# Splitting the down product of a mixture-of-experts kernel into three rounded terms, with weights split ahead of time

## The diff under test

Each expert's `w1` and `w3` are split once into high and low parts: 32 jobs spread over the attention tiles load a matrix, split it on ScalarE and VectorE, and store both parts (1 MB) in DRAM. In the slots these parts are loaded and used as they are, so that only `w2` is still split in each slot. The hidden values are split as well (`hidden_lo`), and the down product becomes 12 rounded matmuls of 256 columns. The load of a new expert is now 1 MB of `w1` parts, 0.5 MB of `w2` and 1 MB of `w3` parts; the ring holds four experts, and the load's guard follows its size. The split of `w2` moves to the end of the slot's order on ScalarE and VectorE.

```diff
...
-    WB = 8
+    WB = 4
+    MH = KB * HID
+    JOBS = 2 * NE
...
+        early = ExitStack()
+        stg = sb("stg", [P, 2, 2, MH], F32R, early)
+        early.close()
...
-        wup = sb("wup", [P, 2, 2, 2, KB * HID], F32R, fs)
-        wexp = sb("wexp", [P, WB, 3, KB * HID], F32, fs)
+        wup = sb("wup", [P, 2, 2, MH], F32R, fs)
...
+        wexp = sb("wexp", [P, WB, 4, MH], F32R, fs)
+        wraw = sb("wraw", [P, WB, MH], F32, fs)
...
-        hidT = sb("hidT", [P, HB, P], F32, fs)
+        hidT = sb("hidT", [P, 2, HB * P], F32R, fs)
...
+        split_d = nc.dram_tensor("split_weights", (NE, 2, P, 2 * MH), F32, kind="Internal").ap()
...
+        W1, W3 = 0, 2
+
+        def jobs(i):
+
+            at_tile = lambda k: max(k - 2, 0) * JOBS // (T - 3)
+            return range(at_tile(i), at_tile(i + 1)) if i < T - 1 else range(0)
...
@@ -364,6 +389,22 @@
...
+            def stage(j):
+                u = j % 2
+                if j < 2:
+                    sp.wait_ge(s_wtr, 13)
+                else:
+                    sp.wait_ge(s_jst[u], (j // 2) * 16)
+                sp.dma_start(stg[:, u, 1, :].bitcast(F32), (w1v, w3v)[j % 2][j // 2]).then_inc(s_win[u], 16)
+
+            def keep(j):
+                sp.wait_ge(s_jlo, j + 1)
+                sp.dma_start(split_d[j // 2, j % 2], stg[:, j % 2, :, :].rearrange("p k f -> p (k f)").bitcast(F32)).then_inc(
+                    s_jst[j % 2], 16)
+
...
+                for j in jobs(i - 1):
+                    keep(j)
+                for j in jobs(i):
+                    stage(j)
...
                 sp.wait_ge(s_mm, T * CPT)
+                for u in range(2):
+                    sp.wait_ge(s_jst[u], (JOBS // 2) * 16)
                 for k in range(KEPT):
-                    for n, wv in enumerate((w1v, w2v, w3v)):
-                        sp.dma_start(wexp[:, k, n, :], wv[k]).then_inc(s_w0[k], 16)
+                    sp.dma_start(wexp[:, k, W1:W1 + 2, :].rearrange("p k f -> p (k f)").bitcast(F32), split_d[k, 0]).then_inc(s_w0[k], 16)
+                    sp.dma_start(wraw[:, k, :], w2v[k]).then_inc(s_w0[k], 16)
+                    sp.dma_start(wexp[:, k, W3:W3 + 2, :].rearrange("p k f -> p (k f)").bitcast(F32), split_d[k, 1]).then_inc(s_w0[k], 16)
...
@@ -400,16 +445,14 @@
                 if st == SLOTS:
                     return
                 e, new, b = (table(sp, k, s) for k in (EXPERT, NEW, BUF))
-                waits = []
-                if st is None or st >= GR:
-                    waits.append((s_whi, s * 2 + (1 - 2 * GR)))
                 if st is None or st >= WB:
-                    waits.append((s_fy, s - (WB - 1)))
-                if waits:
-                    wait_apart(sp, *waits)
-                for n, wv in enumerate((w1v, w2v, w3v)):
-                    sp.dma_start(wexp[:, one(b), n, :].rearrange("p o f -> p (o f)"),
-                                 wv[one(e), :, :].rearrange("o p f -> (o p) f"), cond=new == 1).then_inc(s_w[r], 16)
+                    wait_apart(sp, (s_fy, s - (WB - 1)))
+                sp.dma_start(wexp[:, one(b), W1:W1 + 2, :].rearrange("p o k f -> p (o k f)").bitcast(F32),
+                             split_d[one(e), 0].rearrange("o p f -> (o p) f"), cond=new == 1).then_inc(s_w[r], 16)
+                sp.dma_start(raw(b),
+                             w2v[one(e), :, :].rearrange("o p f -> (o p) f"), cond=new == 1).then_inc(s_w[r], 16)
+                sp.dma_start(wexp[:, one(b), W3:W3 + 2, :].rearrange("p o k f -> p (o k f)").bitcast(F32),
+                             split_d[one(e), 1].rearrange("o p f -> (o p) f"), cond=new == 1).then_inc(s_w[r], 16)
...
+            def staged_hi(j):
+                u = j % 2
+                act.wait_ge(s_win[u], (j // 2) * 16 + 16)
+                if j < 2:
+                    act.wait_ge(s_wtr, 13)
+                else:
+                    act.wait_ge(s_jst[u], (j // 2) * 16)
+                act_copy(stg[:, u, 0, :], stg[:, u, 1, :].bitcast(F32)).then_inc(s_jhi, 1)
...
+                    if c >= 6:
+                        for j in jobs(i):
+                            if c == 6 + j - jobs(i)[0]:
+                                staged_hi(j)
...
-            def split_hi(s, r, m, st, b, n):
+            def split_hi(s, r, m, st, b):
...
                     waits.append((s_w[r], m * 48 + 48))
                 if st is None or st >= 2:
-                    waits.append((s_fh, s * 2 + (n - 3)))
-                if waits:
-                    wait_apart(act, *waits)
-                act_copy(wup[:, r % 2, n, 0, :], matrix(b, n)).then_inc(s_whi, 1)
-
-            for n in range(2):
-                split_hi(0, 0, 0, 0, 0, n)
+                    waits.append((s_fh, s * 2 - 2))
+                wait_apart(act, *waits)
+                act_copy(wup[:, r % 2, 0, :], raw(b)).then_inc(s_whi, 1)
...
@@ -785,16 +838,14 @@
                 if st is None or st >= 1:
                     act.wait_ge(s_fm, s)
                 nc.scalar.activation(sil[:, :], rzb[:, :], ACT.Silu).then_inc(s_fs, 1)
-                if two_on:
-                    split_hi(*ahead, b, 0)
                 if st is None or st + 1 < SLOTS:
                     copy_slot_xT(s + 1, (r + 1) % GR, None if st is None else st + 1)
-                if two_on:
-                    split_hi(*ahead, b, 1)
                 act.wait_ge(s_fth, s + 1)
                 if st is None or st >= 1:
                     act.wait_ge(s_fy, s)
-                act_copy(hidT[:, :, :].rearrange("p k m -> p (k m)"), tp2[:, :]).then_inc(s_fte, 1)
+                act_copy(hidT[:, 0, :], tp2[:, :]).then_inc(s_fte, 1)
+                if two_on:
+                    split_hi(*ahead, b)
...
+
+            def staged_lo(j):
+                u = j % 2
+                dve.wait_ge(s_jhi, j + 1)
+                V_.tensor_tensor(stg[:, u, 1, :], stg[:, u, 1, :].bitcast(F32), stg[:, u, 0, :].bitcast(F32),
+                                 ALU.subtract).then_inc(s_jlo, 1)
...
+                for j in jobs(i):
+                    staged_lo(j)
...
-            def split_lo(s, r, b, n):
-
-                wait_apart(dve, (s_whi, s * 2 + (n + 1)))
-                V_.tensor_tensor(wup[:, r % 2, n, 1, :], matrix(b, n),
-                                 wup[:, r % 2, n, 0, :].bitcast(F32), ALU.subtract).then_inc(s_wlo, 1)
+            def split_lo(s, r, b):
+
+                wait_apart(dve, (s_whi, s + 1))
+                V_.tensor_tensor(wup[:, r % 2, 1, :], raw(b),
+                                 wup[:, r % 2, 0, :].bitcast(F32), ALU.subtract).then_inc(s_wlo, 1)
+
+            def hidden_lo(s):
+                dve.wait_ge(s_fte, s + 1)
+                V_.tensor_tensor(hidT[:, 1, :], tp2[:, :], hidT[:, 0, :].bitcast(F32), ALU.subtract).then_inc(s_ftl, 1)
...
@@ -1168,9 +1229,6 @@
                     V_.tensor_tensor(hid[:, :], nb[:, :], sil[:, :], ALU.mult).then_inc(s_fm, 1)
                 if st is None or st + 1 < SLOTS:
                     tokens_lo(s + 1, (r + 1) % GR, st)
-                if two_on:
-                    for n in range(2):
-                        split_lo(s + 2, (r + 2) % GR, b, n)
                 if st is None or st >= 1:
                     v = (r - 1) % WR
                     dve.wait_ge(s_fy, s)
@@ -1190,6 +1248,9 @@
                     link(V_.tensor_scalar(lanew[:, w, 1:2], xg[:, r, F + 3:F + 4], e, xg[:, r, F + 1:F + 2],
                                           ALU.is_equal, ALU.mult))
                     V_.tensor_tensor(lanew[:, w, 0:1], lanew[:, w, 0:1], lanew[:, w, 1:2], ALU.add).then_inc(s_lw, 1)
+                    hidden_lo(s)
+                if two_on:
+                    split_lo(s + 2, (r + 2) % GR, b)
...
@@ -1446,36 +1507,44 @@
             def slot(s, r, m, st):
                 here = st is None or st < SLOTS
                 if here:
+                    b0 = table(pe, BUF, s)
+                    waits = []
+                    if st is not None and st < KEPT:
+                        waits.append((s_w0[st], 48))
+                    if st != 0:
+                        waits.append((s_w[r], m * 48 + 48))
+                    wait_apart(pe, *waits)
                     pe.wait_ge(s_fxl, s + 1)
                     for n, acc in enumerate((rzb, nb)):
                         if st is None or st >= 1:
                             pe.wait_ge((s_fs, s_fm)[n], s)
-                        pe.wait_ge(s_wlo, s * 2 + (n + 1))
-
+                        if n == 1:
+                            pe.wait_ge(s_wlo, s + 1)
                         terms = [(k, a, b) for k in range(KB) for a, b in ((0, 0), (1, 0), (0, 1))]
                         for k, a, b in terms:
-                            ins = mm(acc[:, 0:HID], xT[:, r % WR, a, k * P:(k + 1) * P],
-                                     wup[:, r % 2, n, b, k * HID:(k + 1) * HID], start=(k, a, b) == terms[0],
+                            lo, hi = k * HID, (k + 1) * HID
```

(67 more changed lines are left out.)

## The computation

```python
x = x + gnn(layernorm(x), adj, ...)          # dense 4096 x 4096 attention, GRU update
h = layernorm(x)
top_probs, top_idx = top_k(softmax(h @ gate_w + gate_b), 2)
h1 = einsum('bsd,edh->bseh', h, w1)          # w1, w2: 16 x 256 x 512
h2 = einsum('bsd,edh->bseh', h, w2)
hidden = silu(h1) * h2
expert_out = einsum('bseh,eho->bseo', hidden, w3)   # w3: 16 x 512 x 256
out = x + sum over the two chosen experts of weight * expert_out
```

## The kernel as it stood

| | before |
|---|---|
| median of 3 runs | 1200.93 us (1194.07 to 1204.47) |
| profiled execution, its own time | 1192.29 us |
| span of the profile | 1190.4 us |
| PE busy | 1125.0 us (95%) |
| DVE busy | 970.5 us (82%) |
| ACT busy | 808.3 us (68%) |
| mean granted clock of TensorE | 0.979 |

### Profiler output for the unedited kernel

How to read it: one execution, slowest core, us unless ns; L and a number is a source line. 1 busy time by engine, 2 the same in 40 slices (tenths; PEclk the granted TensorE clock), 3 DMA queues, 4 the chain that set the end, 5 groups by cost and what they waited for, 6 DMA issues and landing times.

```text
span 1190.4 us, 26079 instructions
## 1 busy us (share of the span) xinstructions
PE 1125.0 (95%) x7573; PEld 1033.0 (87%) x7574; DVE 970.5 (82%) x2389; ACT 808.3 (68%) x1197; POOL 576.1 (48%) x537
## 2 busy tenths in 40 slices
PE   5889999999999999999999995299999999999997
PEld 3688999999999999999999994188888888888886
DVE  6757888888888988888888876488888888888884
ACT  4878777777777777777777751266666666666663
POOL 3424354545455454545454312446565556565553
PEclk8999999999999999999999998599999999999999
DMA  8545565565646465555556414133534555525430
GB/s 258 61 49 63 67 68 77 65 74 67 81 63 84 65 76 72 71 76 66 73 70 76 64 14 133 44 87 51 145 56 102 148 136 137 140 49 151 101 45 1
DMA packets 64004, 98.99 MB, mean 83 GB/s; under 512 B 11703, under 2 KB 38328, under 8 KB 63906
## 3 DMA queue, kind: packets, MB, share of 16 engines
q0 software_dynamic: 35824, 52.58, 35.3%
q1 hardware_dynamic: 28082, 45.19, 13.1%
HBM read 216.36 MB, written 19.10 MB: 198 GB/s over the span
## 4 chain that ended last, share of the span: by engine, by line
PE 91%; DVE 3%; DMA 2%; ACT 1%; issue 1%; POOL 1%; POOLq 0%; SPq 0%; DVEq 0%
PE bank L1457 19%; PE bank L1200 17%; PE bank L1471 11%; PE bank L1304 10%; PE bank L1305 10%; PE bank L1303 10%; PE bank L1329 8%; PE bank L1334 4%; PE bank L1233 1%; PE bank L1355 1%; PE bank L1221 1%; DMA scr<-in_L_gnn_a 1%; ACT V L556 1%; DMA lists<-expert_lists,list_row 0%; DMA expert_lists<-tok,posi 0%
## 5 line engine op out<-in xcount | busy, mean ns | idle before, releaser
L1303 PE MATMUL bank<-V,pc 128*128 128x258 f32 x1024 | 310.5, 303 | 0.6 <-DVE pc L876 0.6
L1304 PE MATMUL bank<-V,pc 128*128 128x258 f32 x1024 | 291.3, 285 | 0.0
L1305 PE MATMUL bank<-V,pc 128*128 128x258 f32 x1024 | 288.9, 282 | 0.0
L531 ACT ACTIVATE pc<-bank 128x512 fp32r<-128x512 f32 x256 | 153.1, 598 | 135.4 <-PE bank L1200 130.3
L1457 PE MATMUL bank<-wup,xT 128*128 128x512 f32 x948 | 241.1, 403 | 0.9 <-DVE xT L1108 0.9
L876 DVE TENSOR_TENSOR pc<-bank,pc 128x512 fp32r<-128x512 f32 x256 | 176.3, 689 | 60.0 <-ACT pc L531 56.4
L505 POOL DMA_INDIRECT out<-ysc,cidx x79 | 136.7, 1730 | 161.6 <-DMA out<-ysc,cidx 71.3
L1457 PEld LDWEIGHTS bank<-wup,xT 128*128 128x128 f32 x948 | 174.6, 191 | 36.2 <-DVE xT L1108 1.3
L421 POOL MEMSET adjb<- 128x1024 bf16 x128 | 152.3, 1190 | 103.5 <-DVE dmx L860 103.2
L1305 PEld LDWEIGHTS bank<-V,pc 128*128 128x128 f32 x1024 | 195.6, 191 | 0.0
L1304 PEld LDWEIGHTS bank<-V,pc 128*128 128x128 f32 x1024 | 195.4, 191 | 0.0
(11 more groups left out here) (162 smaller groups left out, 1687.9 us busy)
## 6 DMA issues: line engine op xcount, KB each, us to landing
wexp<-in_L_ffn_w SPq DMA_DIRECT2D x243, 512.0 KB, 8.0
adjb<-in_adj POOLq DMA_DIRECT2D x128, 256.0 KB, 6.1
token_rows<-xrow SPq DMA_DIRECT2D x32, 130.0 KB, 5.2
E<-in_x SPq DMA_DIRECT2D x8, 512.0 KB, 9.1
xin<-in_x SPq DMA_DIRECT2D x32, 128.0 KB, 5.0
out<-xin SPq DMA_DIRECT2D x32, 128.0 KB, 4.6
xg<-token_rows,gidx POOLq DMA_INDIRECT x79, 3.6
out<-ysc,cidx POOLq DMA_INDIRECT x79
```

The source lines that it names most:

```text
L531: act_copy = lambda o, i: nc.scalar.activation(o, i, ACT.Copy)
L1303: mm(acc[:, 0:VW], hi, V[:, j, 0, :], start=j == 0, stop=False)
L1304: mm(acc[:, 0:VW], hi, V[:, j, 1, :], start=False, stop=False)
L1305: ins = mm(acc[:, 0:VW], lo, V[:, j, 0, :], start=False, stop=j == T - 1)
```

## Timing with the edit

The edit cost 4.4% of the run time.

| | before | after |
|---|---|---|
| median | 1200.38 us (1194.07 to 1204.47) | 1252.4 us (1251.25 to 1255.66) |
| ratio | | 1.0438, 95% interval [1.0392, 1.0484] |
| span of the profile | 1190.4 us | 1250.1 us |
| PE / DVE / ACT busy | 1125.0 / 970.5 / 808.3 us | 1138.3 / 969.2 / 754.5 us |
| mean granted clock of TensorE | 0.979 | 0.96 |

The change makes the kernel 52 us slower. From the page of after: the busy line, the granted clock in 40 slices, and the chain of waits by engine and by line.

The account below looks back on a forecast made before the run. The prediction took TensorE to bound both stages, with expert loads coming onto the path after the change. Its sum was 1201 - 21 + 5 + 49 = 1234, so about 1230 us, range 1184 to 1258.

Parts of the forecast that it names:

- loads come onto the path, at 3.5 us for each of 14: In the slots, loads for 14 of 16 experts take longer than the 6.9 us available without loss, costing 49 us.
- The load's length, forecast at 9 to 12 us: Transfer of one new expert's 2.5 MB in the slots, expected to take 9 to 12 us.
- The gain of 21 us, 0.27 a slot, from the new down product: In 79 slots, twelve matmuls of 0.116 us make 1.39 us in place of 1.66, saving 21 us in all.
- The 5 us allowed for the split jobs in the attention tiles: The 32 split jobs on ScalarE and VectorE mostly fit into idle time in the attention tiles; 5 us allowed.
- The rival, no load waited for and 1182 us: Longer rows let split parts land within 7 us, no load is waited for, 1182 us; faster by over 1%: 0.23.
- the forecast's sum of 1234 us: Whole kernel: 1201 less 21 for the down product, plus 5 for split jobs, plus 49 for loads.

## Review

### Why the prediction was right, and where its sum was off

The main cause of the slowdown is the wait for expert weights that the ring of four brings. ScalarE waits 62.1 us in 14 waits for weights, TensorE stands 44.0 us in the slots where it stood for none before, and the lower clock after the long waits costs an estimated 23 us more. The time moved the way that was forecast and for the reason that was forecast, but by 52 us in place of 33. With the same ring and the same loads, but `w2` loaded first so that the split waits for it alone, the kernel took 1219.3 us in place of 1252.4; with a ring of six it took 1218.3.

- **That loads come onto the path, at 3.5 us for each of 14: right, and a little high in size.** TensorE stood 38.5 us in 13 waits for the hidden product, 3.0 us each. The mechanism was the one forecast: load after the down product four slots back, split at the end of ScalarE's slot, its rest on VectorE and the hidden product behind it. The load's length, forecast at 9 to 12 us, was 9.8 us from issue to split in the one load followed through the timeline. Halving the ring in the kernel of before, with nothing else changed, cost 80 us: the lead matters even with the old size of 1.5 MB. With the ring of four and loads of 1.5 MB, the low parts of `w1` and `w3` left out of them, the changed kernel took 1229.1 us, so the larger load is about half of the standing (20.5 us in place of 38.5).
- **What the sum left out: the clock.** It counted the standing time alone. In one load TensorE stood 3.30 us, and then its granted clock was 0.50 for more than 5 us of solid work: six up products took 2.92 us in place of 1.64. The clock fell to 0.50 after each of the twelve waits of 2.6 to 4.1 us, and over the slots this is about 23 us, half as much again as the standing. The Trainium skill, in "TensorE: Matmul & The Clock Gate", section "HAM oscillation — how this bites in real kernels", describes a kernel whose waits for DMA let the clock fall so that the next work starts slow; the trace here agrees, with 0.95 as mean clock of the slots against 1.00 before.
- **The gain of 21 us, 0.27 a slot, from the new down product: mis-sized, it was 10.** The down product itself became about 0.2 us shorter: 1.73 to 1.51 or 1.53 us, where the forecast had 1.66 to 1.39. The slot became only 0.13 us shorter, 5.17 to 5.04 us in the kernel with a ring of six and an eighth of each scatter's rows, where nothing else held it up. TensorE now also reads the buffer's number and waits for weights at the start of each slot, which may be where the rest went.
- **The 5 us allowed for the split jobs in the attention tiles: not needed.** TensorE's busy time in 600 us of tiles stayed at 598.5 us; 26 us more of VectorE fitted into its idle time.
- **The rival, no load waited for and 1182 us: not what happened, and it would not have been enough.** With the split's waits for loads taken away, by a ring of six or by `w2` first, the kernel stayed at 1218 to 1219 us. A second limit came up under the first: output scatters, each waiting for the one before, which took up to 9.8 us to land. VectorE waited 37.0 us for them with a ring of six. With an eighth of each scatter's rows the same kernel took 1187.4 us. The prediction did not ask who else uses the DMA engines while 2.5 MB come in.

The terms add up: 44 of standing, 23 of clock, less 10 gained, with 1.6 at the start and 1 at the end, make 59.6 us; the spans of the two profiled executions differ by 59.7 us, the medians by 52.0 us. The sum is a check only in part: the 10 us were first found as what was left of the slots' time after standing and clock, and the kernel with an eighth of each scatter then measured them by themselves. In the forecast's sum of 1234 us, 23 us of clock and 11 us of gain that was not there are missing, with 3 us at the start and the end, and 5 us each of standing and of tiles are too much: 1261 us by the rows, 8 us above the measured median, since the profiled execution of before ran 8 us below its own median.

### What to carry to other kernels

Before shrinking a ring to make room for something else, work out the lead that is left: from the moment a buffer comes free to the moment when the first engine asks for it, against a load's time from issue to landing. Let a wait cover only the transfers that its reader needs, above all on an engine whose queue holds work for the bottleneck behind it. And price standing of TensorE at more than its length, since the work after it can run at half the clock.

### What the runs showed that was not expected

- The output scatters were a hidden second limit with little to spare. Before the change GpSimd waited 71.3 us for them, and no other engine did; with slots 0.13 us shorter and loads a megabyte larger they held VectorE for 35 to 37 us in the two kernels whose split no longer waited for a whole load, and still 24.2 us with a ring of six and loads of 1.5 MB, which took 1200.4 us.
- A scatter's landing took 3.8 us in the median and 9.8 us at most in the ring of six. The Trainium skill says in "DMA: Bandwidth & Descriptors", section "Issuing engines are not separate DMA queues", that transfers of all issuing engines run on the same 16 DMA engines and interleave. The trace fits that: around a load that SyncE issued at 943.4 us, GpSimd's scatters started 4.0, 4.9 and then 9.3 us apart, the long step beside the load. That the load slows the scatter is argued from this place and from the shorter wait with smaller loads.
- Eight output buffers in place of four, with a ring of six, did not make the kernel faster: 1226.1 against 1218.3 us by the medians, a difference that the intervals do not clear. VectorE's wait for scatters fell to 6.8 us, but TensorE waited 19.4 us in place of 5.2 for gathered tokens: the gathers, which share GpSimd's queue with the scatters, came later.
